# Overflow tiles of a mixture-of-experts kernel: two experts each, with weights read again into a ring, and a second product in quarters of the array

## Chip, cores and metric

The kernel runs on one core of one Trainium2 chip. The metric is the device time of one execution in microseconds; the median of three runs of the kernel before is 220.63 us (220.59 to 222.05).

## What is computed

An attention-like block adds softmax weights to x, and a mixture of experts with two shared experts works on the layer-normalised result. Cut to what matters for the change:

```python
n, d, E, F, K = 1024, 256, 64, 64, 4          # tokens, width, experts, width of an expert, choices
_, topk_idx = jax.lax.top_k(logits + router_bias, K)
combine = zeros((n, E)).at[arange(n)[:, None], topk_idx].add(topk_scores)
g = einsum('nd,edf->enf', flat, Wg)
u = einsum('nd,edf->enf', flat, Wu)
hw = silu(g) * u * combine.T[:, :, None]
out = einsum('enf,efd->nd', hw, Wd)
for i in range(2):                              # shared experts, hidden width 256
    out = out + (silu(flat @ Sg[i]) * (flat @ Su[i])) @ Sd[i]
```

All values are float32. 1024 x 4 choices go to 64 experts, unevenly: 27 experts have more than 64 choices, 8 of these more than 128, none more than 192 (counted from the inputs).

## The kernel before

**Stages.** Attention, normalisation, router and top-4 fill the first 50 us, while SyncE loads all expert weights (wgu_sb: gate and up, wd_sb: down). Then the choices are listed: every choice has a rank among those of its expert, and matmuls of one-hot matrices (`one_hot`, `value`, `list_tokens`, L674, L468, L980) turn ranks into lists of token numbers, tok for the pair tiles and tok_over for the overflow tiles. z_rows in DRAM holds the normalised tokens.

**Tiles.** A pair tile holds two experts with up to 64 tokens each, their ranks 0 to 63; there are NP = 32. Ranks from 64 on go to overflow tiles of one expert and up to 128 tokens. Their number is known only at run time: turns of U = 4 tiles, two turns unrolled (HEAD), the rest in a hardware loop whose count is read into a register (`turn_count`).

**A step** (`over_tiles`, L231, calls each engine's `step`). GpSimd gathers the 128 rows of a tile into xg (ring of XB = 4, L362 and L374). TensorE, in step s, transposes xg of tile s (L1016), does the gate/up product of tile s-1 into pb2 or pb3 (L1047 for pairs: two column halves, one per expert; L1051 for overflow, where the expert's number is a register), transposes h of tile s-2 (L1070, L1072) into pb7, and does the second product of tile s-3 (L1083), one matmul of 128x128 by 256 columns into pb4 or pb5 by turns. VectorE copies xg's transpose to xgT (L805) and multiplies silu(gate) by up into hh2 or hh (L819, L824); for an overflow tile it puts h into the half that the parity of the expert asks for, since wd_sb holds two experts on top of one another. ScalarE does the silu (L494), copies h's transpose to hT (L503) and copies y from PSUM to ysb (L513). SyncE stores ysb to y_slots in DRAM (L285, L291; ring of YB = 4). Engines run in order; every handover is a semaphore: TensorE waits on y_sb of two tiles before (L1080) ahead of the second product.

**Around the loop.** The shared experts' first product is split into 8 units of four matmul pairs (`unit`, L911): EARLY = 3 are done before the tiles, 5 after them, with the second shared product (L1119). After the last y store has landed GpSimd gathers each token's four rows back (L394, 32 gathers into a ring of 8), and VectorE adds them by their weights (L859) and the shared part (L866); SyncE writes out (L297).

Of the kernel before, what the change touches and what calls it, by code (L numbers as in the profile page):

```python
# [15 lines left out]
F32 = mybir.dt.float32  # L16
# [9 lines left out]
P = 128  # L26
# [4 lines left out]
N = B * S  # L31
# [5 lines left out]
MAXOV = 64  # L37
SLOTS = (NP + MAXOV) * P
STEP = N
# [6 lines left out]
SKIP = 5001.0  # L46
# [3 lines left out]
HEAD = 2  # L50
XB = 4
YB = 4
GU_LAG, D_LAG = 1, 3
LG_BANK = (4, 6)
NC = 8
EARLY = 3
NR = NJ // GJ


def build_xattn_moe(nc, x, proj, amask, kmask, router, task, b2, rbias, shared, wgu, wd, out):  # L60
# [3 lines left out]
    with ExitStack() as ctx:  # L64
# [3 lines left out]
        def sem(name):  # L68
# [3 lines left out]
        wgu_sb = sb("wgu_sb", [P, E, DC, 2 * F])  # L72
        wd_sb = sb("wd_sb", [P, E // 2, D])
# [33 lines left out]
        hh2 = sb("hh2", [P, 2, P])  # L107
# [8 lines left out]
        pair_lanes = sb("pair_lanes", [P, P, GJ], F16)  # L116
# [37 lines left out]
        slot_i = sb("slot_i", [P, 3, NJ], I32)  # L154
        slot_h = sb("slot_h", [P, 2, NJ], F16)
        oh_lane = (sc[:, :, :, :].rearrange("p a c s -> p (a c s)").bitcast(F16)
                   .rearrange("p (n l j) -> p n l j", n=2, j=GJ))
        oh_tile = sb("oh_tile", [P, 2, MAXOV, GJ], F16)
        oh_val = sb("oh_val", [P, 2, MAXOV, GJ], F16)
        empty = sb("empty", [P, MAXOV])  # L160
# [3 lines left out]
        cmp = sb("cmp", [E, MAXOV], BF16)  # L164
        tile_e = sb("tile_e", [P, 2, MAXOV], I32)
        gu_at = sb("gu_at", [1, MAXOV + 2 * U], I32)
        parity = sb("parity", [P, 2, MAXOV])
# [7 lines left out]
        pb = [ctx.enter_context(nc.psum_tensor(f"pb{i}", [P, 512], F32)) for i in range(8)]  # L175
# [5 lines left out]
        ld_gu = [sem(f"ld_gu{n}") for n in range(8)]  # L181
        ld_d = [sem(f"ld_d{n}") for n in range(4)]
# [16 lines left out]
        slot8_ok, slotf, onehot, valued, listed, tok_step = (  # L199
            sem("slot8_ok"), sem("slotf"), sem("onehot"), sem("valued"), sem("listed"), sem("tok_step"))  # L200
        cmp_ok, turns_step, expert_ps, expert_step, at_ok = sem("cmp_ok"), sem("turns_step"), sem("expert_ps"), sem("expert_step"), sem("at_ok")
# [20 lines left out]
        def last_turn_end(eng):  # L222


            return eng.value_load(turns[0:1, 1:2], min_val=U, max_val=MAXOV - 2 * U) + 2 * U
# [27 lines left out]
        def _(sp):  # L253
# [914 lines left out]
```

## Time and profile before

| | |
|---|---|
| median of three runs | 220.63 us |
| the profiled execution | 220.59 us, of which the span from first to last instruction is 218.8 |
| TensorE busy | 173.7 us, 79% of the span |
| VectorE, ScalarE, GpSimd busy | 133.2, 89.1, 111.2 us |
| start to first gather | 59.3 us |
| pair tiles, first transposes to those of the first overflow tile | 66.6 to 118.3 us |
| overflow tiles, to the end of the last y copy | 118.3 to 163.5 us |
| first to last return gather | 168.4 to 211.0 us |

A line of the timeline is one or several instructions: start and length in us, engine, line of the code, operation, output<-input by tile, count, and in brackets the idle time before it and what ended it. PEld is TensorE's loading of weights, which can run under a matmul; SPq is SyncE's queue. Ends of matmuls are modelled, so starts are compared.

### The profile page before, as it was taken

How to read it: one execution, taken by the hardware profiler on the slowest of the kernel's cores; microseconds unless marked ns; L12 is line 12 of the kernel's file. 1: busy time of each engine (PE TensorE's matmuls, PEld its weight loads, DVE VectorE, ACT ScalarE, POOL GpSimd, SP SyncE). 2: the span in 40 equal slices, each digit the busy share in tenths (PEclk: the TensorE clock that was granted, in tenths of full speed). 3: DMA queues.
4: the chain of work that ended last, by engine and by line, in shares of the span. 5: the costliest groups of instructions: out<-in, count | busy, mean ns of one | idle time of the engine just before them, and what ended most of it. 6: DMA issues, size and time to landing. Idle time of an engine off the chain costs nothing.

```text
span 218.8 us, 4118 instructions
## 1 busy us (share of the span) xinstructions
PE 173.7 (79%) x963; PEld 124.0 (57%) x965; DVE 133.2 (61%) x528; ACT 89.1 (41%) x271; POOL 111.2 (51%) x121
## 2 busy tenths in 40 slices
PE   0980259998896999999999979999979799675600
PEld 0450158654634887777778968888844574253400
DVE  2995981178866775899897756666521304764450
ACT  2637378317324664556556635555551101200000
POOL 6692211001174653667665766676201777777740
PEclk9999999999889999999999999999999999996555
DMA  6999999993021443455444342443331333354432
GB/s 143 300 379 348 348 363 363 378 359 128 1 65 47 130 116 108 106 150 162 124 145 131 108 135 90 136 122 113 100 103 44 96 96 96 97 145 120 125 118 69
DMA packets 29825, 34.50 MB, mean 158 GB/s; under 512 B 4248, under 2 KB 27561, under 8 KB 29680
## 3 DMA queue, kind: packets, MB, share of 16 engines
q1 hardware_dynamic: 25392, 25.90, 36.1%
q0 software_dynamic: 4416, 8.41, 15.1%
q8 instruction: 7, 0.11, 0.3%
q14 instruction: 10, 0.08, 0.1%
HBM read 27.99 MB, written 9.96 MB: 173 GB/s over the span
## 4 chain that ended last, share of the span: by engine, by line
PE 60%; DVE 13%; issue 7%; POOL 6%; ACT 6%; DMA 5%; POOLq 1%; DVEq 0%; ACTq 0%
PE pb L923 12%; PE pb L1083 11%; PE pb L1047 8%; PE pb L1016 6%; PE pb L1051 5%; POOL z L394 5%; PE pb L1070 3%; PE pb L1119 3%; PE pb L984 3%; DVE sc L558 2%; DMA proj_sb<-in_proj 2%; DMA xg<-z_rows,tok_now 2%; PE pb L888 2%; PE pb L894 2%; PE pb L908 2%
## 5 line engine op out<-in xcount | busy, mean ns | idle before, releaser
L362 POOL DMA_INDIRECT xg<-z_rows,tok x32 | 33.0, 1031 | 29.2 <-issue 12.3
L394 POOL DMA_INDIRECT z<-y_slots,slot_i x32 | 32.5, 1016 | 23.4 <-DMA y_slots<-ysb 13.3
L1083 PE MATMUL pb<-wd_sb,hT 128*128 128x256 f32 (+1 forms) x120 | 37.1, 392 | 0.0
L374 POOL DMA_INDIRECT xg<-z_rows,tok_now x28 | 27.9, 998 | 14.2 <-issue 11.5
L923 PE MATMUL pb<-zT,shared_sb 128*128 128x512 f32 x64 | 33.1, 671 | 0.7 <-ACT ysb L513 0.7
L805 DVE COPY xgT<-pb 128x256 f32<-128x256 f32 x60 | 25.3, 423 | 11.0 <-PE pb L1016 10.0
L513 ACT ACTIVATE ysb<-pb 128x256 f32<-128x256 f32 x60 | 23.1, 384 | 11.7 <-PE pb L1083 10.7
L1016 PEld LDWEIGHTS pb<-ident,xg 128*128 128x128 f32 x120 | 22.4, 198 | 7.4 <-issue 3.1
L1016 PE MATMUL pb<-ident,xg 128*128 128x128 f32 x120 | 24.2, 285 | 2.5 <-DMA xg<-z_rows,tok_now 1.3
L494 ACT ACTIVATE sg<-pb 128x64 f32<-128x64 f32 x60 | 13.4, 224 | 28.9 <-PE pb L1047 17.9
L1119 PE MATMUL pb<-shared_sb,hsh 128*128 128x256 f32 x64 | 18.1, 442 | 7.9 <-DVE xs L866 6.5
L859 DVE SCALAR_TENSOR_TENSOR xs<-z,wgt,xs 128x256 f32<-128x256 f32 x32 | 15.5, 483 | 12.8 <-DMA z<-y_slots,slot_i 11.6
L1047 PE MATMUL pb<-wgu_sb,xgT 128*64 128x128 f32 x256 | 21.0, 285 | 1.1 <-DVE xgT L805 1.1
L923 PEld LDWEIGHTS pb<-zT,shared_sb 128*128 128x128 f32 x64 | 13.1, 212 | 15.5 <-issue 15.4
L1119 PEld LDWEIGHTS pb<-shared_sb,hsh 128*128 128x128 f32 x64 | 13.5, 217 | 13.1 <-DVE xs L866 6.2
L1083 PEld LDWEIGHTS pb<-wd_sb,hT 128*128 128x128 f32 x120 | 19.7, 204 | 1.7 <-issue 0.6
L824 DVE SCALAR_TENSOR_TENSOR hh<-sg,parity,pb 128x64 f32<-128x64 f32 x56 | 13.2, 277 | 9.7 <-ACT sg L494 9.1
L1051 PE MATMUL pb<-wgu_sb,xgT 128*128 x112 | 17.7, 280 | 0.0
L464 ACT ACTIVATE qkT<-pb 128x512 f32<-128x512 f32 x8 | 4.8, 597 | 31.2 <-PE pb L923 31.2
L503 ACT ACTIVATE hT<-pb 128x128 f32<-128x128 f32 x60 | 16.5, 276 | 2.0 <-PE pb L1072 1.1
L819 DVE TENSOR_TENSOR hh<-sg,pb 64x64 f32<-64x64 f32 x64 | 13.9, 217 | 4.8 <-ACT sg L494 3.0
L1047 PEld LDWEIGHTS pb<-wgu_sb,xgT 128*64 128x64 f32 x256 | 13.3, 136 | 5.2 <-DVE xgT L805 1.7
(165 smaller groups left out, 241.1 us busy)
## 6 DMA issues: line engine op xcount, KB each, us to landing
wgu_sb<-in_wgu SPq DMA_DIRECT2D x8, 1024.0 KB, 10.6
y_slots<-ysb SPq DMA_DIRECT2D x60, 128.0 KB
wd_sb<-in_wd SPq DMA_DIRECT2D x4, 1024.0 KB, 12.0
shared_sb<-in_shared SPq DMA_DIRECT2D x1, 1536.0 KB, 8.4
xs<-in_x SPq DMA_DIRECT2D x4, 256.0 KB, 4.1
z_rows<-z SPq DMA_DIRECT2D x4, 256.0 KB, 9.2
out<-xs SPq DMA_DIRECT2D x8, 128.0 KB, 2.0
xg<-z_rows,tok POOLq DMA_INDIRECT x32
```

The lines of the kernel that those rows point to most:

```text
L362: g.indirect_dma_start(xg[:, n, :], None, z_dram, bass.IndirectOffsetOnAxis(ap=tok[:, t:t + 1], axis=0), bounds_check=N - 1, oob_is_err=Fa ...
L374: g.indirect_dma_start(xg[:, n, :], None, z_dram, bass.IndirectOffsetOnAxis(ap=tok_now[:, n:n + 1], axis=0), bounds_check=N - 1, oob_is_er ...
L394: g.indirect_dma_start(z[:, j % NC, :].bitcast(I32), None, y_dram, bass.IndirectOffsetOnAxis(ap=slot_i[:, 0, j:j + 1].bitcast(U32), axis=0 ...
L503: a.activation(hT[:, n, :], pb[7][:, 0:P], ACT.Identity).then_inc(hT_sb, 1)
L513: a.activation(ysb[:, n, :], pb[4 + m % 2][:, 0:D], ACT.Identity).then_inc(y_sb, 1)
L805: v.tensor_copy(xgT[:, n, :, :], pb[n][:, 0:D].rearrange("p (c n) -> p c n", c=DC)).then_inc(xT_sb, 1)
L923: ins = t.matmul(pb[2 * (n % 2) + g][:, :], sgu_sb[:, i, g, h, hc * P:(hc + 1) * P], zT[:, h, blk * 512:(blk + 1) * 512], start=(h == 0), ...
L1016: ins = t.transpose(pb[n][:, h * P:(h + 1) * P], xg[:, m, h::DC], ident[:, :])
L1047: ins = t.matmul(pb[2 + n][h, 0:2 * F], xgT[:, n, c, h], wgu_sb[:, 2 * q + g, c, :], start=(c == 0), stop=(c == DC - 1))
L1051: ins = t.matmul(pb[2 + n][:, 0:2 * F], xgT[:, n, h, :], wgu_sb[:, bass.ds(gu_of[k], 1), h, :].rearrange("p o f -> p (o f)"), start=(h == ...
L1083: t.matmul(pb[4 + n][:, 0:D], hT[:, n, :], wd_sb[:, q, :] if pair else wd_sb[:, bass.ds(d_of[k], 1), :].rearrange("p o d -> p (o d)"), sta ...
L1119: ins = t.matmul(pb[4 + i % 4][:, 0:D], hsh[:, q, i * P:(i + 1) * P], sd_sb[:, q, :], start=(q == 0), stop=(q == NSH * DC - 1))
```

## The change

Ranks from 64 on are grouped by 64 instead of 128, and two groups, each of any expert, form an overflow tile with the shape of a pair tile. So gate/up product, silu and h are done alike for both kinds of tile, and parity and registers for the expert go from TensorE. The weights of an overflow tile's two experts are read again from DRAM into `w_over`, a ring of WB = 4 slots of two experts (384 floats per partition and expert, 196,608 B): SyncE reads the two expert numbers into registers and issues two loads. The first four slots are filled behind pair tiles 16, 19, 22 and 25; a further tile's two loads follow the store of y of the tile four before it. All weights of an expert lie in one row of `w_sb`; the down weights are split into two column halves, laid on partitions 0 to 63 and 64 to 127.

The second product becomes four matmuls of 64x64 weights and 128 columns in the four quarters of the array (two experts by two halves of the output), into both pb4 and pb5; h stands in both halves of hT. ScalarE copies y from both banks with one instruction. TensorE's lags change: h is transposed at lag 3, the second product is at lag 4, and both the wait for hT and that for y of the tile before stand ahead of the transpose of h. The order in a step becomes: transposes of xg, transpose of h, gate/up product, second product. ScalarE's order becomes hT, silu, y.

The listing writes 64 lanes by 64 groups for both kinds, scales the lane matrix with the token number once (`lane_no`) and uses it again for the overflow; EARLY is 2, HEAD is 1.

```diff
-MAXOV = 64
+MAXG = 64
+MAXOV = MAXG // 2
 SLOTS = (NP + MAXOV) * P
...
+WB = 4
+NC = 8
+EARLY = 2
+NR = NJ // GJ
...
-        wgu_sb = sb("wgu_sb", [P, E, DC, 2 * F])
-        wd_sb = sb("wd_sb", [P, E // 2, D])
+        w_sb = sb("w_sb", [P, E, WE])
+        w_over = sb("w_over", [P, WB, 2, WE])
...
+        one_hots = hsh[:, 2, :].bitcast(F16).rearrange("p (w n l j) -> p w n l j", w=2, n=2, j=GJ)
+        oh_lane, oh_group = one_hots[:, 0], one_hots[:, 1]
...
+        pairs = [ctx.enter_context(nc.psum_tensor(f"pb{2 * i}", [P, 2, 512], F32)) for i in range(4)]
+        pb = [pairs[i // 2][:, i % 2, :] for i in range(8)]
...
+            def load_over(group, n):
+
+                _, experts = nc.values_load_multi_w_load_instructions(
+                    group_e[0:1, bass.ds(group, 2)], engines=[mybir.EngineType.SP], min_val=0, max_val=E - 1,
+                    skip_runtime_bounds_check_because="VectorE has bounded the expert of every group by E - 1")
+                for g, e in enumerate(experts):
+                    sp.dma_start(w_over[:, n, g, :], weights[bass.ds(e, 1), :, :].rearrange("o p n -> p (o n)")).then_inc(ld_over[n], 16)
...
+                if t in (16, 19, 22, 25):
+                    if t == 16:
+                        sp.wait_ge(expert_ok, 2)
+                    load_over((t - 16) // 3 * 2, (t - 16) // 3)
...
+            def store(turn, k):
+                sp.wait_ge(y_sb, turn * U + (NP + k + 1))
+                sp.dma_start(y_dram[bass.ds((turn * U + (NP + k)) * P, P), :],
+                             ysb[:, k % YB, :].bitcast(I32)).then_inc(y_out[k % YB], 16)
...
+            with sp.Fori(0, n_turns - 1) as turn:
                 for k in range(U):
+                    store(turn, k)
...
+                    load_over(turn * (2 * U) + 2 * (k + WB), k % WB)
+            for k in range(U):
+                store(n_turns - 1, k)
...
+            def value(r):
...
+                    a.activation(lane_no[:, r, :, c * K:(c + 1) * K], oh_lane[:, r % 2, :, c * K:(c + 1) * K], ACT.Identity,
...
+                tile = which(4)
...
+                    a.activation(ysb[:, n, :].rearrange("p (c d) -> p c d", c=2), pairs[2][:, :, 0:P], ACT.Identity).then_inc(y_sb, 1)
...
+            def one_hot_lanes(r):
...
+                v.tensor_tensor(oh_lane[:, n, :, :], lanes[:, 0:HB, :],
...
+                v.tensor_tensor(oh_group[:, n, :, :], keys,
...
-                    if pair:
-                        if q >= 2:
-                            dve.wait_ge(hT_ps, q - 1)
-                        for g in range(2):
-                            h = slice(g * HB, (g + 1) * HB)
-                            ins = v.tensor_tensor(hh2[h, n, h], sg[h, n, :], pb[2 + n][h, F:2 * F], ALU.mult)
-                        ins.then_inc(h_ok, 1)
-                    else:
-                        dve.wait_ge(hT_ps, q + (NP - 1))
-                        for par in range(2):
-                            ins = v.scalar_tensor_tensor(hh[:, n, par, :], sg[:, n, :], parity[:, par, bass.ds(q, 1)],
-                                                         pb[2 + n][:, F:2 * F], ALU.mult, ALU.mult)
+                    if not pair or q >= 2:
+                        dve.wait_ge(hT_ps, at - 1)
+                    v.tensor_tensor(hh[:, n, :, :], sg[:, n, :].unsqueeze(1).broadcast_to([P, 2, F]),
+                                    pb[2 + n][:, F:2 * F].unsqueeze(1).broadcast_to([P, 2, F]), ALU.mult).then_inc(h_ok, 1)
...
-            unit(2, 0)
-            unit(2, 1)
...
+                down = which(4)
+                if down:
+                    pair, q, m, r = down
+                    at = q if pair else q + NP
+                    pe.wait_ge(hT_sb, at + 1)
+                    if not pair or q >= 1:
+                        pe.wait_ge(y_sb, at)
+                    if not which(3):
+                        t.transpose(pb[7][:, 0:P], hh[:, m % 2, :, :].rearrange("p a f -> p (a f)"), ident[:, :])
+                tile = which(3)
+                if tile:
+                    pair, q, m, r = tile
+                    n = m % 2
+                    at = q if pair else q + NP
+                    pe.wait_ge(h_ok, at + 1)
+                    if not pair or q >= 1:
+                        pe.wait_ge(hT_sb, at)
...
+                    if not pair:
+                        pe.wait_ge(ld_over[m], r * (32 // WB) + 32)
+                    elif q % 4 == 0:
+                        pe.wait_ge(ld_w[q // 4], 16)
+                    for c in range(DC):
+                        for g in range(2):
+                            h = slice(g * HB, (g + 1) * HB)
+                            w = w_sb[:, 2 * q + g, :] if pair else w_over[:, m, g, :]
+                            ins = t.matmul(pb[2 + n][h, 0:2 * F], xgT[:, n, c, h], w[:, c * 2 * F:(c + 1) * 2 * F],
+                                           start=(c == 0), stop=(c == DC - 1))
...
+                    for c in range(2):
+                        f = slice(c * F, (c + 1) * F)
+                        for g in range(2):
+                            h = slice(g * HB, (g + 1) * HB)
+                            w = w_sb[f, 2 * q + g, :] if pair else w_over[f, m, g, :]
+                            ins = t.matmul(pb[4 + c][h, 0:P], hT[f, n, h], w[:, DC * 2 * F:],
+                                           start=True, stop=True)
+                    ins.then_inc(y_ps, 1)
...
-                    t.matmul(pb[4 + n][:, 0:D], hT[:, n, :],
-                             wd_sb[:, q, :] if pair else wd_sb[:, bass.ds(d_of[k], 1), :].rearrange("p o d -> p (o d)"),
-                             start=True, stop=True).then_inc(y_ps, 1)
```

## Rows read from the trace of the kernel before

**Rows 1.** Page, head and slices: span, granted clock in tenths, GB/s, 40 slices.
```profile
span 218.8 us, 4118 instructions
...
PEclk9999999999889999999999999999999999996555
...
GB/s 143 300 379 348 348 363 363 378 359 128 1 65 47 130 116 108 106 150 162 124 145 131 108 135 90 136 122 113 100 103 44 96 96 96 97 145 120 125 118 69
```
**Rows 2.** Stage table, pair loop: length, busy per engine (instructions), clock, DMA share, GB/s.
```profile
72.00:96.00 24.00, 24.00 (x205) 18.98 (x203) 17.33 (x71) 13.99 (x46) 13.60 (x14) 1.00 0.43 121
```
**Rows 3.** Timeline of one pair step and the start of the next.
```profile
117.12 0.42 PEld L1047 LDWEIGHTS pb<-wgu_sb,xgT 128*64 128x64 f32 x8
...
117.71 0.33 PE L1070 MATMUL pb<-ident,hh 128*128 128x128 f32 x1
...
117.88 0.60 PE L1083 MATMUL pb<-wd_sb,hT 128*128 128x256 f32 x2
...
118.31 0.39 PE L1016 MATMUL pb<-ident,xg 128*128 128x128 f32 x2
118.51 0.38 ACT L513 ACTIVATE ysb<-pb 128x256 f32<-128x256 f32 x1 [0.16 <-PE pb L1083]
118.63 0.42 PEld L1047 LDWEIGHTS pb<-wgu_sb,xgT 128*64 128x64 f32 x8
```
**Rows 4.** Timeline, gate/up product of two neighbouring overflow tiles, and the loop entry.
```profile
121.26 0.61 PE L1051 MATMUL pb<-wgu_sb,xgT 128*128 x4
...
122.48 0.61 PE L1051 MATMUL pb<-wgu_sb,xgT 128*128 x4
...
130.13 0.50 PE L1016 MATMUL pb<-ident,xg 128*128 128x128 f32 x2 [1.28 <-DMA xg<-z_rows,tok_now]
```
**Rows 5.** Groups by line: the overflow gathers, busy us, mean ns, idle before.
```profile
L374 POOL DMA_INDIRECT xg<-z_rows,tok_now x28 | 27.9, 998 | 14.2 <-issue 11.5 <-DVE tok_now L807 2.8
```
**Rows 6.** Timeline, copy and store of one tile; then single lines, ns min/median/max.
```profile
142.08 0.38 ACT L513 ACTIVATE ysb<-pb 128x256 f32<-128x256 f32 x1 [0.36 <-PE pb L1083]
...
142.66 0.33 SPq L291 DMA_DIRECT2D y_slots<-ysb  x1
...
L291 SPq FUSED_REGOPS  x28: 46/46/77, 124.2 to 163.6; - x28
...
L1102 PEldq TENSOR_LOAD <-gu_at x9: 336/357/535, 114.3 to 160.5; - x9
...
L268 SPq DMA_DIRECT2D wgu_sb<-in_wgu x8: 429/693/5722, 6.7 to 43.1; - x8
```
**Rows 7.** DMA issues: count, KB each, median us from issue to landing.
```profile
out<-xs SPq DMA_DIRECT2D x8, 128.0 KB, 2.0
...
z<-y_slots,slot_i POOLq DMA_INDIRECT x32, 2.8
...
proj_sb<-in_proj SPq DMA_DIRECT2D x1, 288.5 KB, 4.1
```
**Rows 8.** Stage table, two stretches of the tail, columns as in rows 2.
```profile
196.00:198.00 2.00, 0.00 (x0) 0.00 (x0) 1.13 (x3) 0.00 (x0) 1.69 (x2) 1.00 0.46 130
...
204.00:206.00 2.00, 2.00 (x6) 1.64 (x5) 0.76 (x2) 0.00 (x0) 1.51 (x2) 0.50 0.60 182
```
**Rows 9.** Timeline before the pair loop: units on TensorE, their products, the first xgT.
```profile
58.34 7.11 PE L923 MATMUL pb<-zT,shared_sb 128*128 128x512 f32 x12
...
62.95 1.27 DVE L789 TENSOR_TENSOR hsh<-qkT 128x512 f32<-128x512 f32 x2
...
67.22 0.75 DVE L805 COPY xgT<-pb 128x256 f32<-128x256 f32 x2
```
**Rows 10.** Timeline: the last y copy, the first and the last return gather.
```profile
163.08 0.38 ACT L513 ACTIVATE ysb<-pb 128x256 f32<-128x256 f32 x1 [0.20 <-PE pb L1083]
...
168.38 1.00 POOL L394 DMA_INDIRECT z<-y_slots,slot_i  x1 [13.29 <-DMA y_slots<-ysb]
...
210.02 1.00 POOL L394 DMA_INDIRECT z<-y_slots,slot_i  x1 [0.30 <-issue]
```

More of the change, by code:

```diff
@@ L45, with build_xattn_moe @@
 ROUND = 12582912.0
-SKIP = 5001.0
 EPS = 1e-5
 U = 4
-HEAD = 2
 XB = 4
 YB = 4
-GU_LAG, D_LAG = 1, 3
+WB = 4
+NC = 8
+EARLY = 2
+NR = NJ // GJ
 LG_BANK = (4, 6)
[L55 to L60, printed above, removed]
+HEAD = 1
+def build_xattn_moe(nc, x, proj, amask, kmask, router, task, b2, rbias, shared, weights, out):
     z_dram = nc.dram_tensor("z_rows", (N, D), F32, kind="Internal").ap()
@@ L180, in build_xattn_moe @@
         ld_x = [sem(f"ld_x{b}") for b in range(B)]
-        ld_gu = [sem(f"ld_gu{n}") for n in range(8)]
-        ld_d = [sem(f"ld_d{n}") for n in range(4)]
+        ld_w = [sem(f"ld_w{n}") for n in range(8)]
+        ld_over = [sem(f"ld_over{n}") for n in range(WB)]
         step_ok = sem("step_ok")
@@ L1054, in step @@
-                    ins.then_inc(gu_ps, 1)
-                if (s is None or s >= NP) and k == U - 1:
-                    for reg, e in zip(last_gu, gu_of[U - (D_LAG - GU_LAG):]):
-                        pe.reg_mov(reg, e)
-                if (s is None or s >= NP) and k == 1:
-                    for reg, e in zip(next_gu, load_at(first + U)):
-                        pe.reg_mov(reg, e)
-                tile = which(2)
-                if tile:
-                    pair, q, m, r = tile
-                    n = m % 2
-                    at = q if pair else q + NP
-                    pe.wait_ge(h_ok, at + 1)
-                    if not pair or q >= 1:
-                        pe.wait_ge(hT_sb, at)
-                    if pair:
-                        t.transpose(pb[7][:, 0:P], hh2[:, n, :], ident[:, :]).then_inc(hT_ps, 1)
-                    else:
-                        t.transpose(pb[7][:, 0:P], hh[:, n, :, :].rearrange("p a f -> p (a f)"), ident[:, :]).then_inc(hT_ps, 1)
@@ L1073, in step @@
-                tile = which(D_LAG)
-                if tile:
-                    pair, q, m, r = tile
-                    n = m % 2
-                    at = q if pair else q + NP
-                    pe.wait_ge(hT_sb, at + 1)
-                    if not pair or q >= 2:
-                        pe.wait_ge(y_sb, at - 1)
-                    if pair and q % 8 == 0:
-                        pe.wait_ge(ld_d[q // 8], 16)
-                    t.matmul(pb[4 + n][:, 0:D], hT[:, n, :],
-                             wd_sb[:, q, :] if pair else wd_sb[:, bass.ds(d_of[k], 1), :].rearrange("p o d -> p (o d)"),
-                             start=True, stop=True).then_inc(y_ps, 1)
@@ L1097, in _ @@
-            last_gu = [ctx.enter_context(pe.register(f"last_gu{n}")) for n in range(D_LAG - GU_LAG)]
-            next_gu = [ctx.enter_context(pe.register(f"next_gu{n}")) for n in range(U)]
-            def load_at(step):
-                _, vals = nc.values_load_multi_w_load_instructions(
-                    gu_at[0:1, bass.ds(step, 4)], engines=[mybir.EngineType.PE], min_val=0, max_val=E - 1,
-                    skip_runtime_bounds_check_because="VectorE has bounded the expert of every tile by E - 1")
-                return list(vals)
@@ L1107, in _ @@
-            end = over_tiles(pe, step, 4, lambda: (turn_count(pe), last_turn_end(pe)))
+            end = over_tiles(pe, step, 5, lambda: (turn_count(pe), last_turn_end(pe)))
             pe.wait_ge(xT_sb, end + NP)
```

210 lines of the change are left out of this document (78 added, 132 removed).

## The prediction, made before the changed kernel was run

> **What bounds the kernel now.** I read the busy shares first, then the stages, then single steps of the two tile loops, then the queue of SyncE, and last the handover into the tail. The page says that TensorE is busy 79% and at full clock until shortly before the end [rows 1]; the stage table shows why that matters: in the pair loop TensorE is busy for 24.00 of 24 us [rows 2]. One pair step runs from the weight loads of the gate/up product at 117.12 to those of the next at 118.63, 1.51 us [rows 3]. In it the second product (L1083) holds the array for 118.31 - 117.88 = 0.43 us; that is two instructions of 256 columns, so 128 columns of one instruction cost 0.107 us. The two transposes of the next tile and the way back to the gate/up product take 118.63 - 118.31 = 0.32, of which 0.21 are columns and 0.11 a gap at the change from full to half-width matmuls. The gate/up product itself takes 117.71 - 117.12 = 0.59, its eight weight loads 0.42 of it [rows 3]. An overflow step takes 122.48 - 121.26 = 1.22 us while nothing interrupts it, and the loop entry after the unrolled turns costs 1.28 us once [rows 4]. 28 overflow tiles run [rows 5]. After the last tile nothing on TensorE ends the span: the return gathers on GpSimd follow one another from 168.38 to 211.02, one per 1.3 us [rows 10]. So a microsecond gained or lost before 163.46 (the end of the last y copy) moves the end one for one, and work put into the tail is free while TensorE has slack there.
>
> **The number of tiles.** Counting the chosen experts of the reference's inputs: 27 of the 64 experts have more than 64 choices, none more than 192, and 8 of them more than 128. Before, that is 27 tiles, rounded to 7 turns of four, the 28 of the trace [rows 5]. After, it is 27 + 8 = 35 groups of 64, 18 tiles, 5 turns, 20 tiles. Eight steps go.
>
> **Start.** One unit of the shared experts (eight of the twelve instructions of L923) leaves the place before the loop [rows 9]. The first copy xgT at 67.22 then waits only for VectorE's two products of units 0 and 1, which end at 62.95 + 1.27 = 64.22: **-3.0 us**. The listing exchanges one 128x1024 and one small comparison per round for two of 128x512, and scales on ScalarE once instead of twice; I take nothing for it, bounds -0.9 to +3.0 for start and listing together.
>
> **The pair step.** Now each tile writes both banks pb4 and pb5, and the transpose of h in the next step waits for y_sb of the tile before. Before, two tiles alternated and this wait was never last. From the start of the second product to the end of the y copy passes 118.51 + 0.38 - 117.88 = 1.01 us [rows 3]. The step becomes a circle: transpose of h 0.107 and the gap 0.107, together 0.21; gate/up product with the gap behind it 0.59, second product to the end of the copy 1.01, semaphore back 0.06 (an estimate; it lies between nothing and the 0.20 that SyncE takes to wake [rows 6]): 1.87 us. This takes the second product at 0.42, as the eight weight loads of the same 64 columns take in the gate/up product [rows 3]; the bounds are 0.21 (all four quarters at once, two instructions of 0.107 each) and 0.85 (the eight instructions one behind the other). 32 x (1.87 - 1.51) = **+11.5 us**. VectorE's single h product in place of two, and GpSimd's gathers at 1.3 us, both fit under 1.87 us and cost nothing; at a step under 1.3 us the gathers would bind.
>
> A rule of the Trainium skill is weighed here (page "TensorEngine Tiling (Array Packing)", section "Tiling Modes"): the 64x64 mode is four independent tiles that load weights and multiply in parallel, but a change of mode drains the array. The drain agrees with the 0.11 us gap [rows 3], and the change adds one such gap per step, which lies under the y copy. The independence would give the second product 0.21; by it the pair loop would gain 32 x 0.21 = 6.7 us on my sum. I take the row, because the half-width weight loads of the gate/up product, which the same independence should have spread, stand one behind the other.
>
> **The overflow step, the main term.** SyncE's loop stores y of overflow tile j and only then loads the weights of tile j+4 into the slot that j has left. The gate/up product of j+4 stands at step j+5, the second product of j at step j+4. So the ring of four gives one step of lead, not four, and each further load waits for the store of the step before: load, gate/up product, second product, y copy, store, next load. Tiles 0 to 3 are loaded in the pair loop; the other 16 go round this circle.
>
> Its length: landing to TensorE 0.06 likewise; gate/up 0.59; second product to end of copy 1.01; copy end to the issue of the store 142.66 - 142.46 = 0.20; the store's issue 0.33; reading two expert numbers into registers 0.36 (the row is TensorE's); address arithmetic 0.10 (two of 0.05); issue of the first load 0.43; arithmetic 0.05 [rows 3, 6]. That is 3.13 us until the second load is issued. From there to its landing: two loads of 196,608 B, 393 KB. The lower bound is 2.0, a store of 128 KB; the upper is 4.1, the 288 KB load at the start, which shared the engines with others [rows 7]. A return gather lands 128 KB in 2.8, of which GpSimd itself needs 1.0 [rows 7, 10]; with (393 - 131) KB at 363 GB/s, a mid slice of the loads [rows 1], that is 1.8 + 0.7 = 2.5. I take 2.5. The circle is 5.63 us.
>
> The clock then comes in. In the tail the granted clock stood at 1.00 through 2 us without a matmul and was 0.50 (1.2 GHz) shortly after, with TensorE busy by spells [rows 8]. In the circle TensorE would have about 1.5 us of work in 5.6. I take the lower level: weight loads and columns of both products double, 0.42 + 0.42 more, so 6.47 us. The transposes lie under the load either way.
>
> Overflow in all: five steps at 1.87 (four tiles are loaded) 9.35, loop entry 1.3, 16 x 6.47 = 103.5, three draining steps at 0.21 + 1.01 + 0.06 = 1.28, 3.8: 117.95 us. Before, from the transposes at 118.31 to the end of the last copy at 163.46, it is 45.15. **+72.8 us**.
>
> **Tail.** The extra unit (eight instructions of 512 columns, 3.4 us at 0.107 per 128) lies beside the return gathers. If TensorE comes out of the loop at the lower clock, it reaches the units later, and the mixing behind them holds the gathers for a while: **+1.5**, bounds 0 and 4.
>
> **Sum.** The profiled execution took 220.59 (span 218.8 and 1.8 around it), the median of the three is 220.63. 220.6 - 3.0 + 11.5 + 72.8 + 1.5 = 303.4, so 303.
>
> **Rivals.**
> - *Short circle*: the clock stays at 2.4 GHz and loads land in 2.0: 5.13 us, overflow 96.5, no tail cost: 281. For it: small pauses before 198 did not lower the clock [rows 8].
> - *Long circle*: landing 4.1, lower clock: 8.07 us: 329. For it: the only loads from DRAM that the trace has [rows 7]. Against: those were queued beside each other.
> - *Quarters at once*: second product 0.21 (0.42 at the lower clock): -6.7 in the pair loop, -1.1, -6.7 and -0.6 in the overflow: 288. For it: the two halves of the gate/up product do run side by side, or its eight instructions of 0.107 would take 0.85 and not 0.59 [rows 3]. Against it: its weight loads stand in a row. (It is what the page named above states.)
> - *The reload hides*: if the loads were early after all, 16 steps cost 1.87 and overflow 44.5: 228. The order of the code speaks against it.
> - *Faster*: steps are set by TensorE's columns alone, neither the y copy nor the load on the path: 0.32 + 0.11 + 0.59 + 0.21 + 0.11 = 1.34 us a step, so 5.4 less in the pair loop, and 21 x 1.34 + 1.3 + 3 x 0.53 = 31 in the overflow, 14 less: 198. It decides only if the circle of the reload is below 1.4 us, where the sum equals 220.6 (8.5 + 14.5 + 16 x 1.4 = 45.2); copy, store and issue alone take longer.
>
> **Chances.** Forecast 0.53 (own range 290 to 318), short circle 0.20, quarters at once 0.12, long circle 0.10, hidden reload 0.03, columns alone 0.02. The range 274 to 330 leaves out the last two and the outer parts of the short and the long circle, together under 0.2. Slower by over 1% has 0.97 (the first four and most of the fifth), within 1% 0.01 (a hidden reload with cheaper steps), faster 0.02; 1% is about what a measurement of this kernel can tell from no change.
>
> **What would show it.** GpSimd: 20 overflow gathers. SyncE: 40 loads of 192 KB; in the chain they and TensorE's wait for them in the overflow, 16 times, 4 to 5 us each. Pair steps of 1.87 us in which the transpose of h waits for the y copy. Granted clock near 0.5 from about 135 us on. The gathers' tail of about 43 us unchanged. The forecast is wrong if the gate/up product of overflow tile 4 finds its weights there, or if the wait is for something other than the load.

## The result: slower, 315 us, and the profile after

The changed kernel takes 314.98 us (median of 10 runs, 310.47 to 317.54), the kernel before 222.25 beside it (10 runs); the ratio is 1.410, 95% interval 1.402 to 1.417. The forecast was 303, its own range 290 to 318. The profiled execution took 313.15 us with a span of 311.4, so 92.6 more than the span before [rows 1]. Executions more than 1.5% above the fastest of their kernel are left out of every ratio and of the times under Experiments; without them the changed kernel takes 313.2 us in the median (310.5 to 314.5), and the kernel before still 222.25.

The head, the slices and the chain on the page of after; each digit of PEclk is the granted clock in a fortieth of the span, in tenths:

```profile
span 311.4 us, 4481 instructions
...
PE 197.7 (64%) x1284; PEld 121.2 (39%) x1285; DVE 110.8 (36%) x435; ACT 81.2 (26%) x238; POOL 102.4 (33%) x113
...
PEclk9999999675699999996555555555555557999995
...
PE 51%; DMA 15%; DVE 9%; SPq 9%; issue 6%; ACT 5%; POOL 2%; POOLq 0%; ACTq 0%; DVEq 0%
```

TensorE's share fell from 79% to 64%, and transfers with SyncE's queue make up 24% of the chain. From slice 19 to slice 33, about 142 to 260 us, TensorE has the lower of its two clocks, 1.2 GHz, where before it had the upper one nearly to the end [rows 1]. The stage table (length, busy time and count per engine, granted clock, DMA share, GB/s) shows three stages: the head of the pair loop, the rest of it with the first overflow tiles, and the overflow loop:

```profile
66.00:82.00 16.00, 15.89 (x119) 11.68 (x119) 5.49 (x17) 3.21 (x12) 7.59 (x8) 0.53 0.22 68
82.00:134.00 52.00, 48.94 (x539) 30.94 (x535) 26.96 (x135) 25.12 (x85) 27.41 (x28) 0.98 0.47 144
150.00:247.00 97.00, 38.49 (x264) 21.25 (x264) 10.32 (x40) 12.37 (x42) 8.97 (x9) 0.50 0.25 80
```

In the overflow loop TensorE works 38.49 of 97.00 us; in the pair loop before it worked all the time [rows 2]. Cut at the same four events, the two spans differ as follows.

| stretch | before | after | difference | forecast |
|---|---|---|---|---|
| start to the first gate/up product | 67.69 | 66.11 | -1.6 | -3.0 |
| from there to the transposes of the first overflow tile | 50.6 | 61.9 | +11.3 | +11.5 |
| overflow, to the end of the last y copy | 45.15 | 128.0 | +82.9 | +72.8 |
| return gathers, mixing, output | 55.34 | 55.4 | 0 | +1.5 |

One circle of the overflow loop, from the timeline (start, length, engine, line), answers to [rows 6] and to the overflow step in [rows 4]:

```profile
150.65 1.12 PE L1049 MATMUL pb<-w_over,xgT 128*64 128x128 f32 x8 [4.21 <-DMA w_over<-in_weights]
...
151.70 0.71 PE L1060 MATMUL pb<-w_over,hT 64*64 64x128 f32 x8
...
152.47 0.38 ACT L524 ACTIVATE ysb<-pb 128x256 f32<-128x256 f32 x1 [0.44 <-PE pb L1060]
...
153.03 0.36 SPq L297 DMA_DIRECT2D y_slots<-ysb  x1
...
154.42 0.86 SPq L282 DMA_DIRECT2D w_over<-in_weights  x2
...
157.52 1.12 PE L1049 MATMUL pb<-w_over,xgT 128*64 128x128 f32 x8 [4.12 <-DMA w_over<-in_weights]
```

Gate/up product, second product, copy, store, loads, next gate/up product: each is released by the one ahead of it, and 6.87 us pass. From 143.68 to 248.54 there are 15 such periods, 6.99 us in the mean (6.7 to 7.6). TensorE's waits (total, times, longest) and the two lines of SyncE's queue (ns min/median/max) say where they go:

```profile
PE pb L1049 <- DMA w_over<-in_weights: 67.3, 16, 4.8
```
```profile
L278 SPq TENSOR_LOAD <-group_e x20: 478/719/837, 108.9 to 244.1; - x20
```
```profile
L282 SPq DMA_DIRECT2D w_over<-in_weights x40: 333/337/973, 110.0 to 245.5; - x40
...
DMA to landing us min/median/max: 2.3/2.4/3.2
```

TensorE waits for the reload 16 times, up to 4.8 us, as the prediction said it would. A load takes 2.4 us from issue to landing, and reading the two expert numbers ahead of it (L278) 0.72.

One pair step, the counterpart of [rows 3]:

```profile
92.48 0.42 PEld L1049 LDWEIGHTS pb<-w_sb,xgT 128*64 128x64 f32 x8
...
93.07 0.21 PEld L1060 LDWEIGHTS pb<-w_sb,hT 64*64 64x64 f32 x8 [0.17 <-issue]
...
93.45 0.51 PE L1011 MATMUL pb<-ident,xg 128*128 128x128 f32 x2
93.59 0.38 ACT L524 ACTIVATE ysb<-pb 128x256 f32<-128x256 f32 x1 [0.18 <-PE pb L1060]
...
94.07 0.30 PE L1032 MATMUL pb<-ident,hh 128*128 128x128 f32 x1
94.30 0.31 PEld L1049 LDWEIGHTS pb<-w_sb,xgT 128*64 128x64 f32 x6
```

The step takes 94.30 - 92.48 = 1.82 us. The transpose of h starts 0.10 after the copy's end (93.97), so the circle through the y copy sets it. But the second product is over in 93.45 - 93.07 = 0.38, with the change of shape in it.

### The profile page after: what moved, and what is told of

It is laid out like the page before. It is cut to its first block, busy times and chain, and to the rows that moved or that the text cites. A ratio compares the mean times of both kernels' runs of the same rounds, so it can differ in the third digit from the quotient of the medians.

```text
span 311.4 us, 4481 instructions
## 1 busy us (share of the span) xinstructions
PE 197.7 (64%) x1284; PEld 121.2 (39%) x1285; DVE 110.8 (36%) x435; ACT 81.2 (26%) x238; POOL 102.4 (33%) x113
## 4 chain that ended last, share of the span: by engine, by line
PE 51%; DMA 15%; DVE 9%; SPq 9%; issue 6%; ACT 5%; POOL 2%; POOLq 0%; ACTq 0%; DVEq 0%
PE pb L1049 14%; DMA w_over<-in_weights 13%; PE pb L920 9%; PE pb L1060 8%; PE pb L1011 5%; SPq L278 4%; PE pb L1032 3%; PE pb L981 3%; ACT ysb L524 3%; SPq L282 2%; PE pb L1082 2%; SPq L297 2%; POOL z L408 2%; DVE sc L566 1%; DMA proj_sb<-in_proj 1%
## 5 line engine op out<-in xcount | busy, mean ns | idle before, releaser
L1049 PE MATMUL pb<-w_over,xgT 128*64 128x128 f32 x160 | 20.6, 403 | 67.4 <-DMA w_over<-in_weights 67.3
L823 DVE TENSOR_TENSOR hh<-sg,pb 128x128 f32<-128x128 f32 x52 | 14.9, 287 | 118.6 <-ACT sg L514 118.6
L388 POOL DMA_INDIRECT xg<-z_rows,tok_now x20 | 19.9, 997 | 70.8 <-DVE tok_now L814 67.0
L1049 PEld LDWEIGHTS pb<-w_over,xgT 128*64 128x64 f32 x160 | 13.4, 201 | 72.3 <-issue 36.0
L1049 PE MATMUL pb<-w_sb,xgT 128*64 128x128 f32 x256 | 23.8, 313 | 0.6 <-DVE xgT L812 0.6
L1032 PE MATMUL pb<-ident,hh 128*128 128x128 f32 x52 | 18.7, 360 | 5.7 <-ACT ysb L524 2.1
L1011 PEld LDWEIGHTS pb<-ident,xg 128*128 128x128 f32 x104 | 16.3, 207 | 14.1 <-issue 11.0
L1049 PEld LDWEIGHTS pb<-w_sb,xgT 128*64 128x64 f32 x256 | 15.2, 151 | 5.7 <-issue 1.9
L1060 PE MATMUL pb<-w_sb,hT 64*64 64x128 f32 x256 | 15.1, 309 | 0.0
L1032 PEld LDWEIGHTS pb<-ident,hh 128*128 128x128 f32 x52 | 8.3, 160 | 16.0 <-issue 12.6
## 6 DMA issues: line engine op xcount, KB each, us to landing
y_slots<-ysb SPq DMA_DIRECT2D x52, 128.0 KB, 1.9
out<-xs SPq DMA_DIRECT2D x8, 128.0 KB, 1.9
```

The source lines that it names most:

```text
L388: g.indirect_dma_start(xg[:, n, :], None, z_dram, bass.IndirectOffsetOnAxis(ap=tok_now[:, n:n + 1], axis=0), bounds_check=N - 1, oob_is_er ...
L1011: ins = t.transpose(pb[n][:, h * P:(h + 1) * P], xg[:, m, h::DC], ident[:, :])
L1032: t.transpose(pb[7][:, 0:P], hh[:, n, :, :].rearrange("p a f -> p (a f)"), ident[:, :]).then_inc(hT_ps, 1)
L1049: ins = t.matmul(pb[2 + n][h, 0:2 * F], xgT[:, n, c, h], w[:, c * 2 * F:(c + 1) * 2 * F], start=(c == 0), stop=(c == DC - 1))
L1060: ins = t.matmul(pb[4 + c][h, 0:P], hT[f, n, h], w[:, DC * 2 * F:], start=True, stop=True)
```

## Experiments

A time is the median of the executions that count; an interval is of the ratio to the kernel before, which took 222.1 to 222.8 us beside them. Differences are against after's 313.2.

### Is it the reload? (e1_no_reload)

```diff
                     store(turn, k)
-                    load_over(turn * (2 * U) + 2 * (k + WB), k % WB)
...
-                        pe.wait_ge(ld_over[m], r * (32 // WB) + 32)
+                        pe.wait_ge(ld_over[m], 32)
```

> Left out: the 32 loads in SyncE's overflow loop; the first eight experts' weights in the ring serve all 20 tiles, everything else runs. Theory (the reload's round trip with one step of lead sets the step): a step falls from 7.0 us to the y copy's circle, 1.8, the granted clock stays at 2.4 GHz, overflow 42 us in place of 128, total 225 to 231. Rival (the low clock and TensorE's quarter-array work set the step): a step stays above 3 us, total above 250.

Measured: 230.8 us in one execution (237.0 in the other, the one profiled), and overflow steps of 1.81 to 2.1 us in place of 6.99. So the reload is worth 82 us, more than the whole of the forecast's +72.8 for the overflow. What is left, 8 us over the kernel before, is less than the pair loop's +11.3; the eight steps that no longer run can account for that.

### Loads ahead of the store (e2_load_first)

```diff
                 for k in range(U):
-                    store(turn, k)
+                    sp.wait_ge(y_sb, turn * U + (NP + k + 1))
                     load_over(turn * (2 * U) + 2 * (k + WB), k % WB)
+                    store(turn, k)
```

> SyncE issues a tile's two loads before the store of y instead of behind it; nothing is left out. Theory (SyncE's store lies on the circle): the circle is shorter by the store's issue and its address arithmetic, 0.36 + 0.08 = 0.44 us, sixteen times: about 7 us less, 306 to 308. Rival (landing is set by the traffic on the DMA engines, not by the time of issue): less than 2 us.

Measured: 299.1 us, ratio 1.334 to 1.360: 14.1 us less, twice what I expected. From the timeline of this run and the line of the number reads:

```profile
150.47 0.38 ACT L524 ACTIVATE ysb<-pb 128x256 f32<-128x256 f32 x1 [0.44 <-PE pb L1060]
...
151.61 0.86 SPq L282 DMA_DIRECT2D w_over<-in_weights  x2
...
152.66 0.35 SPq L296 DMA_DIRECT2D y_slots<-ysb  x1
...
154.76 1.12 PE L1049 MATMUL pb<-w_over,xgT 128*64 128x128 f32 x8 [3.36 <-DMA w_over<-in_weights]
```
```profile
L278 SPq TENSOR_LOAD <-group_e x20: 468/476/873, 108.9 to 230.1; - x20
```

From the copy's end (150.85) to the first load 0.76 us pass, in after 154.42 - 152.85 = 1.57. Only 0.35 of the 0.81 is the store. Another 0.24 is the read of the numbers, 476 ns here and 719 behind the store. Most of the remaining 0.22 lies between the instructions, where the store has a wake-up and register arithmetic of its own (0.18 from the copy's end to it, 0.14 from its end to the read; here 0.15 from the copy's end to the read). From the load's issue to the product it is 3.15 (3.10 in after), so the landing did not change.

### Numbers ahead of the wait (e5_numbers_first)

```diff
+                    both = numbers(turn * (2 * U) + 2 * (k + WB))
                     sp.wait_ge(y_sb, turn * U + (NP + k + 1))
-                    load_over(turn * (2 * U) + 2 * (k + WB), k % WB)
+                    load_over(both, k % WB)
```

(against e2_load_first; `numbers` is the read that stood in `load_over`.)

> Loads issued ahead of the store, as in the run before it with the loads first, and SyncE reads the two expert numbers before it waits for the y copy. Theory that the circle of the ring sets the step: copy end to first load issue falls from 0.76 us (of which reading two numbers 0.48) to about 0.25, the period from 6.12 to about 5.6, the time from 299.2 by 16 x 0.5 = 8 to about 291. Rival (SyncE reads the numbers too early to matter, the time is set by the landing alone): 298 to 300.

Measured: 290.7 us, ratio 1.290 to 1.314, as the circle says. The timeline:

```profile
157.49 0.38 ACT L528 ACTIVATE ysb<-pb 128x256 f32<-128x256 f32 x1 [0.44 <-PE pb L1064]
158.04 0.86 SPq L285 DMA_DIRECT2D w_over<-in_weights  x2
...
161.44 1.12 PE L1053 MATMUL pb<-w_over,xgT 128*64 128x128 f32 x8 [2.90 <-DMA w_over<-in_weights]
```

Copy end 157.87, first load 158.04: 0.17 us. The mean of 15 periods is 5.58. With the run before it, 22.5 us of the reload are SyncE's instructions between copy and load. The transfer itself (3.40 from issue to product) is still there.

### Is it the lead? (e4_split, e11_ring8)

Two ways to give the loads more lead with the same bytes. In the first, the gate/up part of a slot is loaded as soon as its product has read it, three steps ahead of the y copy; the core of its edit:

```diff
-                    load_over(turn * (2 * U) + 2 * (k + WB), k % WB)
+                    some = numbers(turn * (2 * U) + 2 * (k + WB), 8)
+                    load_down(some[0:2], k)
+                    sp.wait_ge(gu_ps, turn * U + (NP + k + 4))
+                    load_gu(some[6:8], (k + 3) % WB)
```

> The same bytes are loaded in the same ring, but the gate/up part and the down part of a tile by loads of their own: gate/up of tile j+7 once the gate/up product of j+3 is done, down of j+4 behind the store of j. Each then has more than three steps of lead; SyncE issues four loads per tile in place of two. Theory (lead, not bytes, sets the step): a step falls to SyncE's own issue time, store 0.44, numbers 0.75, four loads of 0.41: 2.8 us; overflow 128 to about 62, total 245 to 252. Rival (393 KB per tile through the DMA engines, or landing time, sets it): above 5 us, total above 285.

Measured: 265.9 us, ratio 1.186 to 1.209: 47 less, so the lead is what counts, but 14 to 21 more than expected. SyncE's queue from the timeline shows the rest:

```profile
160.93 0.36 SPq L314 DMA_DIRECT2D y_slots<-ysb  x1
...
162.50 1.12 PE L1071 MATMUL pb<-w_over,xgT 128*64 128x128 f32 x8 [0.73 <-DMA w_over<-in_weights]
163.43 0.86 SPq L292 DMA_DIRECT2D w_over<-in_weights  x2
...
164.53 0.85 SPq L288 DMA_DIRECT2D w_over<-in_weights  x2
...
165.65 0.36 SPq L314 DMA_DIRECT2D y_slots<-ysb  x1
```

From store to store 4.72 us pass: 2.50 of them lie between the store and the first load, where eight numbers are read by one instruction. It took 1.83 us here; over the 16 tiles it took 0.52 to 0.77 and 1.79 to 1.92 by turns. The slow ones are those of odd tiles, whose eight numbers start at an odd multiple of 8 B, so the start may be the cause; that was not tried. The mean from store to store is 4.23 us, so SyncE had become the bound that I had meant to leave free.

The second keeps the code of SyncE and makes the ring eight slots deep (turns of eight, 24 tiles rather than 20; the further slots lie in parts of hsh, z and qkT that nothing else uses then):

```diff
-U = 4
+U = 8
...
-WB = 4
+WB = 8
...
-                if t in (16, 19, 22, 25):
+                if t in range(16, 32, 2):
```

> A ring of eight tiles in place of four (the further slots lie in buffers that are free by then), turns of eight, so 24 tiles of which 8 are loaded in the pair loop; same code for store, numbers and loads, 4 tiles more than after. Theory that the lead of one step, not the loads as such, made the circle: no step waits for a load; SyncE's own work per tile (store 0.35, numbers 0.72, loads 0.86, arithmetic and waking 0.3) sets 2.2 to 2.4 us for 16 steps and TensorE 1.87 for the rest, overflow about 16 x 2.3 + 8 x 1.87 + 4 = 56 us rather than 128, clock full: 240 to 250. Rival (a load of 393 KB per step slows the gathers and stores, or SyncE's work grows as in the split): 3.4 us and more per step, 260 to 275.

Measured: 241.9 us, ratio 1.078 to 1.100: 71 less, with four more tiles and the same two loads a tile. No wait of TensorE for weights is left among its waits. The timeline, two neighbouring tiles in the middle of the loop:

```profile
150.18 0.35 SPq L308 DMA_DIRECT2D y_slots<-ysb  x1
...
151.35 0.87 SPq L293 DMA_DIRECT2D z<-in_weights  x2
...
152.05 1.12 PE L1060 MATMUL pb<-w_own,xgT 128*64 128x128 f32 x8
...
152.87 0.35 SPq L308 DMA_DIRECT2D y_slots<-ysb  x1
...
154.83 1.12 PE L1060 MATMUL pb<-hsh,xgT 128*64 128x128 f32 x8
```

The step is 2.78 us here (2.4 to 2.8 in the middle of the loop, 1.8 to 2.0 at its end), and TensorE fills it, busy 16.47 of 17 us from 146 to 163 at a granted clock of 0.56 (0.80 as a mean from 130 to 180). Most steps there take 2.68, as long as a pair step at the lower clock in e1_no_reload (second products at 89.67 and 92.35), which waits for no load. SyncE's stores are 2.3 to 2.7 apart, so it is nearly as slow. So the loads, 2.9 us to landing here, are hidden behind a ring of eight: the depth set the circle of after, not the bytes.

### The two smaller terms (e3_late_wait, e6_fill)

```diff
                     pe.wait_ge(hT_sb, at + 1)
-                    if not pair or q >= 1:
+                    if s is None:
                         pe.wait_ge(y_sb, at)
...
+                    if s is not None and (not pair or q >= 1):
+                        pe.wait_ge(y_sb, q if pair else q + NP)
```

> In the unrolled steps (32 pair and 4 overflow) TensorE waits for the y copy of the tile before just ahead of the second product, no longer ahead of the transpose of h; the hardware loop is as it was. Theory (the y copy's circle sets the pair step): the step falls from 1.82 us to TensorE's columns and gaps, 0.21 + 0.23 + 0.59 + 0.38 = 1.41, about 26 times at full clock: 10 to 12 us less, 302 to 305. Rival (the changes of array shape set it): 1.7 and more, under 3 us less.

Measured: 303.5 us, ratio 1.351 to 1.375, 9.7 less, all that the pair step had cost (32 x 0.31 = 9.9). The step itself came out longer than expected, from the timeline:

```profile
101.54 0.66 PE L1049 MATMUL pb<-w_sb,xgT 128*64 128x128 f32 x8
...
102.12 0.45 PE L1062 MATMUL pb<-w_sb,hT 64*64 64x128 f32 x8
...
102.50 0.50 PE L1011 MATMUL pb<-ident,xg 128*128 128x128 f32 x2
...
102.84 0.27 PE L1032 MATMUL pb<-ident,hh 128*128 128x128 f32 x1
...
103.05 0.66 PE L1049 MATMUL pb<-w_sb,xgT 128*64 128x128 f32 x8
```

1.51 us, the step of before [rows 3] and no less: with the wait gone, the quarters bring nothing. Their product takes 102.50 - 102.12 = 0.38 where two instructions on the whole array took 0.43, and the transposes of xg and h, up to what follows each, take 0.34 + 0.21 where they took 0.32 + 0.17 [rows 3]. A gap at one more change of shape would explain both; no run isolates it.

For the clock, each step of the hardware loop got more work for TensorE while it waits:

```diff
+                    if s is None:
+                        for _ in range(2):
+                            t.matmul(pb[6][:, :], ident[:, :], zT[:, 0, 0:512], start=True, stop=True, skip_group_check=True)
                     if not pair:
                         pe.wait_ge(ld_over[m], r * (32 // WB) + 32)
```

> In each hardware-loop step TensorE gets two more products of 128x128 by 512 columns ahead of its wait for the reload, whose results nothing reads. Theory that the overflow steps run at 1.2 GHz because TensorE idles two thirds of each: the granted clock of the loop rises above 0.50, gate/up to second product falls from 1.05 to about 0.6 and the period from 6.99 to 6.2 to 6.5, the time from 315 to 303 to 308. Rival (the wait for the reload is too long for two products to change the clock): the clock stays at 0.50, period and time are as after's, 312 to 318.

Measured: 304.0 us, ratio 1.361 to 1.376, 9.2 less with more work. The stage table and one step of the timeline:

```profile
150.00:238.00 88.00, 63.45 (x320) 28.11 (x319) 10.33 (x40) 12.36 (x42) 8.99 (x10) 0.82 0.28 89
```
```profile
152.79 0.66 PE L1052 MATMUL pb<-w_over,xgT 128*64 128x128 f32 x8 [1.16 <-DMA w_over<-in_weights]
...
153.38 0.45 PE L1063 MATMUL pb<-w_over,hT 64*64 64x128 f32 x8
```

The granted clock rises from 0.50 to 0.82, gate/up to second product falls from 1.05 to 0.59, the mean of 15 periods is 6.35. So the lower clock costs about 0.64 us a circle, as a consequence of the reload, and it was rightly a term of the sum.

### The head of the pair loop (e7_early3)

```diff
-EARLY = 2
+EARLY = 3
...
             unit(1, 1)
+            unit(2, 0)
+            unit(2, 1)
```

> One more unit of the shared expert runs before the pair loop, as in the kernel before. Theory that the first pair steps of the changed kernel run at half clock because the dense products that stood there are gone: the granted clock is full when the pair loop starts, its first steps take 1.8 to 2.0 us rather than 2.8 and the pair loop 58 to 59 us rather than 62, while the start grows by about 3 us, less what the unit takes from the tail (about 2 to 3 us): in sum 311 to 315. Rival (the clock falls for the listing products that lie between, however many units stand before it): the pair loop stays at 61 to 63 us, 314 to 318.

Measured: 314.5 us, ratio 1.410 to 1.428 (after: 1.402 to 1.417): no difference clear of the scatter. Its stage table has full clock where after had 0.53:

```profile
70.00:82.00 12.00, 11.98 (x121) 9.34 (x121) 5.39 (x16) 3.42 (x13) 6.56 (x7) 1.00 0.28 80
```

The pair loop began 3.9 us later (70.02 for 66.11) and its steps 3 to 6 took 2.1 to 2.7 us for 2.8 to 3.7. But the profile of the ring of eight, without the further unit, shows 1.00 from 66 to 82 too. Whether the clock is down at that place differs from execution to execution, and what decides it stays open.

### What the tiles are worth without a reload (e8_none_late, e9_ceiling), and all at once (e10_all, e12_ring8_late)

The next run joins e1_no_reload and e3_late_wait, and the one after it adds the unit of e7_early3; the edits are those shown.

> Leaves out the 32 loads of SyncE's loop (the overflow tiles after the fourth multiply by weights of other experts), and the unrolled steps wait for the y copy just ahead of the second product. What two-expert tiles would be worth without the reload: 230.8 us of the run without reload, less the 11.5 us that the later wait was worth: 218 to 222. Rival (without the reload the listing and the clock at the pair loop's start take over): 226 to 231.

Measured: 218.5 us in one execution and 222.0 to 223.0 in three, beside 222.1 of the kernel before. The mean granted clock was 0.94 in the one and 0.90 to 0.92 in the three, and one of the three is profiled. Two gate/up products of neighbouring overflow tiles:

```profile
141.49 0.66 PE L1047 MATMUL pb<-w_over,xgT 128*64 128x128 f32 x8
...
143.33 0.66 PE L1047 MATMUL pb<-w_over,xgT 128*64 128x128 f32 x8
```

1.84 us a tile, 1.81 to 2.0 over the loop. From the first overflow gate/up product to the last 35.9 us pass (124.5 to 160.4), and 39.7 in the kernel before (120.0 to 159.7, 28 tiles). The eight steps saved are worth 3.8 us. The execution of 218.5 us is faster than the kernel before by about that; the three others show nothing of it, so whether they arrive in the sum is open. Nor is this an upper bound: the hardware loop still waits for the y copy ahead of the transpose of h, and the unrolled overflow tiles ahead of it take 1.51 (124.51, 126.03, 127.53) for the loop's 1.84. I suspected the head of the pair loop, where a step took up to 3.7 us in this profile too; the next run was made for that.

> Leaves out the 32 loads of SyncE's loop, as the run before with the later wait, and runs one more shared unit ahead of the pair loop. The most that two-expert overflow tiles can be worth with the reload free: theory that the half clock at the head of the pair loop is what eats the gain (pair steps 2 to 6 took 2.5 to 3.7 us in that run, 1.51 afterwards): 222.3 less 2 to 4, 218 to 220, the loop shorter by 5 or more and the start longer by about 4. Rival (what the unit costs at the start is all that it brings, as with the reload in): 221 to 224.

Measured: 223.5 us, ratio 1.000 to 1.009. My theory that the pair loop's head eats the gain fell: the last overflow gate/up product came at 158.16, earlier than before's 159.72, and the end still did not. GpSimd's timeline shows why (before, the gathers followed one another at 1.34 us [rows 10]):

```profile
166.58 1.00 POOL L406 DMA_INDIRECT z<-y_slots,slot_i  x1 [15.94 <-DMA y_slots<-ysb]
...
188.15 1.19 POOL L406 DMA_INDIRECT z<-y_slots,slot_i  x1 [6.21 <-DVE xs L854]
```

The return gathers start 1.8 us earlier than before and then stand for 6.21, because VectorE's mixing is late. From 180 to 190 TensorE is busy 10.00 of 10 us with shared units and VectorE only 2.53, so the shared product on TensorE has become the bound of the tail. It was nearly that already in the kernel before, whose gathers once stood for 0.99:

```profile
163.71 7.10 PE L923 MATMUL pb<-zT,shared_sb 128*128 128x512 f32 x16 [0.67 <-ACT ysb L513]
...
184.85 1.19 POOL L394 DMA_INDIRECT z<-y_slots,slot_i  x1 [0.99 <-DVE xs L859]
```

The same sixteen instructions in e9_ceiling:

```profile
163.97 10.14 PE L918 MATMUL pb<-zT,shared_sb 128*128 128x512 f32 x16 [0.71 <-ACT ysb L522]
```

They start no earlier, as 5.81 us pass from the last gate/up product to them where before 3.99 passed, and they take 3.04 us longer: the granted clock is 0.63 from 161 to 170, and before it was 1.00 from 163.46 to 170. So the gain went into a longer drain of the loop and into the clock behind it. I tried nothing against that.

The last two put the remedies together: e10_all is e5_numbers_first with e3_late_wait and one product of e6_fill, e12_ring8_late is e11_ring8 with e3_late_wait and e5_numbers_first.

> All of the reload: numbers read ahead of the wait, loads ahead of the store, the later wait in the unrolled steps, and one extra product of 128x128 by 512 columns in each hardware-loop step, whose result nothing reads. Theory that these are separate terms of one circle and add: 315 less 24, 11.5 and up to 11, 268 to 281, period 4.9 with the clock back and 5.6 without it. Rival (the second half of the circle, load issue to landing, grows when the rest shrinks): period 6 or more, 285 to 292.

Measured: 277.7 us, ratio 1.247 to 1.264. The terms nearly add: 35 of the 41 us that they gave one by one, the filling with two products a step and here with one. Periods vary from 4.6 to 5.7, with 6.5 at the end, at a clock of 0.71.

> The ring of eight, numbers read ahead of the wait for the y copy, loads ahead of the store, and the later wait in the unrolled steps. Theory: pair steps 1.51 (11.5 less), SyncE 2.0 per tile as the numbers take 0.48 there: 226 to 236, still not faster than the kernel before, because even without any reload two-expert tiles gave 222. Rival (gains hidden behind each other): 240 or more; the other rival, faster than 220, would say that the runs without the reload undervalue the tiles.

Measured: 236.2 us, ratio 1.054 to 1.074, at the upper edge of the range and slower than before with the interval well clear of 1. Of the 9.7 that the wait brought elsewhere 5.7 arrived: SyncE needs about 2.3 us a tile there (stores at 138.26, 140.53 and 142.80), not 2.0, and y copies wait for their slot in ysb, up to 1.36 us. No form of the reload that I ran beats the kernel before.

## Why the prediction held, step by step

**The mechanism was the right one.** SyncE's loop gives one step of lead, the gate/up product of each of 16 tiles waits for a circle through product, copy, store and load, and TensorE's clock falls in it. Each link was moved by its own run: the store and the numbers (e2, e5), the clock (e6), the lead (e4, e11), the loads as a whole (e1).

**The circle was 0.52 us too short: 6.99 for 6.47.** The circle shown above took 6.87. Its products up to the copy's end took 1.05 + 1.15 = 2.20, 0.24 less than the sum's 0.59 + 1.01 + 0.84. Copy to store took 0.18 for 0.20, first load to product 3.10 for 3.04. The step that failed is SyncE's, from the store's issue to the first load: 1.39 for 0.79. The read of two numbers was put at 0.36 from one on TensorE [rows 6], and SyncE took 0.72; the rest is arithmetic around it. In sum +0.60 - 0.24 + 0.04 = +0.40, and the mean period is 0.12 longer than this one. 16 x 0.52 = 8.3 of the 10.1 us by which the overflow came out longer. The rest lies in the last steps, which run at the lower clock: 1.63 and 1.68 us from one transpose of h to the next (251.19, 252.82, 254.50) where the sum had 1.28, and 7.49 in all from the last gate/up product to the end of the last y copy. The loop entry was shorter than forecast, 2.78 to the next gate/up product for 1.87 + 1.3.

The landing of 2.5, worked out from a gather and a mid slice of the loads, measured 2.4. The Trainium skill (page "DMA: Bandwidth & Descriptors", section "Rules for kernel authors") says to issue a DMA early and wait for its semaphore late, so that the fixed cost overlaps; the ring of eight agrees, with 2.9 us of landing and no wait left.

**The pair loop came out at +11.3 for +11.5, but not for the reasons given.** The regular step is 0.59 + 0.90 + 0.10 + 0.23 = 1.82, where the sum had 0.59 + 1.01 + 0.06 + 0.21 = 1.87: second product to the copy's end is 0.11 shorter, the way back and the transpose 0.06 longer. That makes 32 x 0.31 = 9.9. The other 1.4 come from the first seven steps, with the listing between them, at a clock of 0.53. Two errors of one size cancelled, which is luck.

The Trainium skill's rule weighed there (page "TensorEngine Tiling (Array Packing)", section "Tiling Modes") came nearer than the row I took: the eight weight loads of the quarters take 0.21 us where those of the halves take 0.42, and the product about 0.27 (an estimate: 0.38 less the gap of 0.11). It names the drain at a change of shape without a price; by the 0.11 of [rows 3] one more change costs about 0.1 us (an estimate). What kept the step from being shorter was the y copy, which both the forecast and the rival had on the path. So *quarters at once* came near the size of the product, 0.27 for its 0.21, and its time, 288, was wrong because the circle's length was elsewhere.

**Start: -1.6 for -3.0.** The unit is gone as said, but the listing cost more. One line of after, the 32 listing products that stand between the units:

```profile
54.95 4.23 PE L981 MATMUL pb<-hsh,sc 128*64 128x64 f16 x32 [0.83 <-DVE hsh L695]
```

It holds TensorE 4.23 us; before, by its timeline, the listing took 3.33 in this place, from 54.55 to 57.88. I had taken nothing for it, with -0.9 to +3.0 as bounds for both.

**Tail: 0 for +1.5.** The gathers stall once, 3.61 us at 283.40 for the mixing, as feared, but start 2.86 us after the last y copy, where before 4.92 passed [rows 10]; the two offset each other. The prediction's statement that a microsecond gained ahead of the last copy moves the end one for one came true for this loss and not for the gain of e9_ceiling, which was lost in the drain and the tail.

**The rivals.** A hidden reload (228) was not to be had with four slots; with eight, e11_ring8 and e12_ring8_late move towards it (241.9 and 236.2). *Short* and *long circle* differ in landing and clock; both terms came out as forecast. *Faster* needed a circle below 1.4 us; it was 6.99.

## What to carry to other kernels

A ring's lead is counted from the step at which a slot becomes free to the step that reads it again, not from its number of slots: four slots whose last reader is three steps behind the first give one step, and eight of them took 71 of 91 us away with every byte still moved. Write the reload as a circle, with every instruction of the issuing queue in it, register reads too, and with the clock that TensorE will have while it waits. And measure first what the change would bring if the new cost were free: here, with the y copy's wait still in the hardware loop, it was 4 us of 222 in one execution of e8_none_late and nothing in the median of e9_ceiling, so tuning the reload alone had little to win.

## What the runs showed of the hardware

- A read of two numbers from SBUF into registers of SyncE took 0.47 to 0.48 us ahead of the transfers, 0.72 behind a store in every tile of after (0.70 to 0.74), and 0.47 to 0.78 in the ring of eight, which has the same order; what decides is open. A read of eight took 0.52 to 0.77 or 1.79 to 1.92, by turns. The Trainium skill (page "Runtime: NRT & Kernel Launch", section "Instruction fetch mechanics") has about 0.2 us per register for such loads from HBM; an estimate by it is 0.4 for two and 1.6 for eight. The 0.47 ahead of the transfers is near it; the 0.72 and the two lengths for eight do not follow it.
- Eight weight loads of 64 rows and 64 columns for the four quarters took 0.21 us, eight of 128 rows and 64 columns 0.42; the product of quarters with the change of shape behind it took 0.38.
- In the overflow loop, with TensorE busy 38.49 of 97.00 us, the granted clock was 0.50; with two more products in each step, 63.45 of 88.00 us, it was 0.82. From 66 to 82 us, with TensorE busy 15.89 and 15.11 of 16 us, it was 0.53 in the execution shown of after and 1.00 in that of the ring of eight.
